# Layer 3 edge stream: the chain to the probabilities one group sooner, rows scaled two groups ahead, four one-hot buffers

## The diff under test

Only layer 3 takes other values; the other layers' order stays. The chain's first step, the score, is made for the chunk after next, behind group 2; the three others for the next chunk stand before group 0 and behind groups 0 and 1. TensorE's part of each step stands behind the second half of its group, the last one (turn_back) too, behind group 2 instead of in the middle of group 3. VectorE scales the rows of group gg + 2 where it scaled those of gg + 1, after the group's second add instead of before it. The one-hot matrices have four buffers instead of three and are built three groups ahead instead of two. TensorE's picks of the own scores move from groups 1 and 2 to groups 0 and 1.

```diff
-    AT = (3, 4, 5, 6) if CS == 32 else (-1, 0, 1, 2)
-    LATE = (NC == 2, NC == 2, NC == 2, False)
+    AT = (2, -1, 0, 1) if NC == 2 else (-1, 0, 1, 2)
+    AHEAD_BY = (2, 1, 1, 1) if NC == 2 else (1, 1, 1, 1)
+    PICK_AT = (0, 1) if NC == 2 else (1, 2)
+    HOTS, SCALED = (4, 2) if NC == 2 else (3, 1)
+    LATE = (NC == 2,) * 4
...
-        oh = room("m_oh", [P, 3, 4, P])
+        oh = room("m_oh", [P, HOTS, 4, P])
...
             def turn_scores(c):
                 pe.wait_ge(S["scored"].sem, S["scored"].at(c + 1))
+                if AHEAD_BY[0] == 2 and c >= 1:
+                    pe.wait_ge(S["probs"].sem, S["probs"].at(c))
...
-                    if c + 1 < NCH:
-                        for k, turn in enumerate(turns):
-                            if AT[k] == i - 1 and LATE[k]:
-                                turn(c + 1)
...
+                    for k, turn in enumerate(turns):
+                        if c + AHEAD_BY[k] < NCH and AT[k] == i - 1 and LATE[k]:
+                            turn(c + AHEAD_BY[k])
+                    if c + 2 < NCH and i in PICK_AT and 8 * PICK_AT.index(i) < chunks[c + 2][1]:
+                        pick_own(c + 2, 8, 8 * PICK_AT.index(i))
...
-                if gg >= 3 and j0 == 0:
-                    dve.wait_ge(S["slot_sums"].sem, S["slot_sums"].at(released(gg - 3)))
+                if gg >= HOTS and j0 == 0:
+                    dve.wait_ge(S["slot_sums"].sem, S["slot_sums"].at(released(gg - HOTS)))
...
-            scale(0)
+            for gg in range(SCALED):
+                scale(gg)
...
-                        scale(gg + 1)
-                        rows_onehot(gg + 2, 0, 2)
+                        if SCALED == 1:
+                            scale(gg + 1)
+                        rows_onehot(gg + HOTS - 1, 0, 2)
                         add_group(c, 2 * i, tiles[1])
-                        rows_onehot(gg + 2, 2, 4)
+                        if SCALED == 2:
+                            scale(gg + 2)
+                        rows_onehot(gg + HOTS - 1, 2, 4)
```

More of the change, by code:

```diff
@@ L1535, in sums @@
                 for k in range(NC):
-                    ins = pe.matmul(pp[:, s % BANKS, k, 0:AW], oh[:, gg % 3, j, :],
+                    ins = pe.matmul(pp[:, s % BANKS, k, 0:AW], oh[:, gg % HOTS, j, :],
                                     rows[:, s % RING, row0[k]:row0[k] + AW], start=True, stop=True)
@@ L1554, in opening @@
                 for k in range(NC):
-                    ins = pe.matmul(pp[:, group % BANKS, k, 0:AW], oh[:, s // 4 % 3, s % 4, :],
+                    ins = pe.matmul(pp[:, group % BANKS, k, 0:AW], oh[:, s // 4 % HOTS, s % 4, :],
                                     rows[:, s % RING, row0[k]:row0[k] + AW], start=True, stop=True, skip_group_check=True)
@@ L1564, in joining @@
                 for k in range(NC):
-                    ins = pe.matmul(pp[:, bass.ds(at, 1), k, 0:AW].rearrange("p a f -> p (a f)"), oh[:, s // 4 % 3, s % 4, :],
+                    ins = pe.matmul(pp[:, bass.ds(at, 1), k, 0:AW].rearrange("p a f -> p (a f)"), oh[:, s // 4 % HOTS, s % 4, :],
                                     rows[:, s % RING, row0[k]:row0[k] + AW], start=False, stop=True, skip_group_check=True)
@@ L1571, in _ @@
             turn_scores(0)
-            if CS == 16 and NCH > 1:
-                pick_own(1, CS)
+            pick_own(1, CS)
             for turn in turns[1:]:
                 turn(0)
+            if AHEAD_BY[0] == 2:
+                turn_scores(1)
             for c, (s0, m) in enumerate(chunks):
@@ L1587, in _ @@
                         sums(gg, 1)
-                    if c + 1 < NCH:
-                        for k, turn in enumerate(turns):
-                            if AT[k] == i - 1 and not LATE[k]:
-                                turn(c + 1)
+                    for k, turn in enumerate(turns):
+                        if c + AHEAD_BY[k] < NCH and AT[k] == i - 1 and not LATE[k]:
+                            turn(c + AHEAD_BY[k])
                     if PAIRS:
@@ L1773, in rows_onehot @@
                 s = gg * 4
-                if gg >= 3 and j0 == 0:
-                    dve.wait_ge(S["slot_sums"].sem, S["slot_sums"].at(released(gg - 3)))
-                dve.tensor_tensor(oh[:, gg % 3, j0:j1, :], iota_row[:, :].unsqueeze(1).to_broadcast([P, j1 - j0, P]),
+                if gg >= HOTS and j0 == 0:
+                    dve.wait_ge(S["slot_sums"].sem, S["slot_sums"].at(released(gg - HOTS)))
+                dve.tensor_tensor(oh[:, gg % HOTS, j0:j1, :], iota_row[:, :].unsqueeze(1).to_broadcast([P, j1 - j0, P]),
                                   g.klo[:, s + j0:s + j1].unsqueeze(2).to_broadcast([P, j1 - j0, P]), ALU.is_equal)
@@ L1816, in chain @@
             def chain(c, at):
[L1818 to L1825, removed]
+                for k, step in enumerate(steps_of):
+                    ahead = c + AHEAD_BY[k]
+                    if AT[k] == at and ahead < NCH:
+                        step(ahead)
+                        if k == 0 and ahead + 1 < NCH:
+                            onehots(ahead + 1)
             onehots(0)
@@ L1830, in _ @@
             score(0)
[L1831 to L1834, removed]
+            onehots(1)
+            if HALVES:
+                own_half(1, 0)
             for step in steps_of[1:]:
                 step(0)
-            if NCH > 1 and CS == 32:
-                onehots(1)
-            for gg in range(2):
+            if AHEAD_BY[0] == 2:
+                score(1)
+                onehots(2)
+            for gg in range(HOTS - 1):
                 rows_onehot(gg, 0, 4)
-            scale(0)
+            for gg in range(SCALED):
+                scale(gg)
             for c, (s0, m) in enumerate(chunks):
-                chain(c + 1, -1)
+                chain(c, -1)
                 for i in range(m // 4):
@@ L1870, in _ @@
                         add(gg, 3, ids)
-                    if HALVES and i == 1 and c + 2 < NCH:
+                    if HALVES and i == PICK_AT[0] and c + 2 < NCH:
                         own_half(c + 2, 0)
-                    chain(c + 1, i)
+                    chain(c, i)
             S["chain"].base += steps[0]
```

## The computation

```python
def _gat_conv(x, src, dst, W, a_src, a_dst, bias, heads, out_ch, n_nodes):
    h = (x @ W).reshape(n_nodes, heads, out_ch)
    alpha_s = jnp.einsum('nhc,hc->nh', h, a_src)
    alpha_d = jnp.einsum('nhc,hc->nh', h, a_dst)
    e = jax.nn.leaky_relu(alpha_s[src] + alpha_d[dst], negative_slope=0.2)
    m = jax.ops.segment_max(e, dst, num_segments=n_nodes)
    ex = jnp.exp(e - m[dst])
    denom = jax.ops.segment_sum(ex, dst, num_segments=n_nodes)
    a = ex / (denom[dst] + 1e-16)
    msg = h[src] * a[:, :, None]
    out = jax.ops.segment_sum(msg, dst, num_segments=n_nodes)
    return out.reshape(n_nodes, heads * out_ch) + bias
...
out1 = _gat_conv(x_norm, src, dst, W1, a_src1, a_dst1, b1, H1, C1, n)
out2 = _gat_conv(x_norm, src, dst, W2, a_src2, a_dst2, b2, H2, C2, n)
x_cat = jax.nn.elu(jnp.concatenate([out1, out2], axis=-1))
unified = x_cat @ Wu + bu
return residual + unified
```

## Where the time went without the edit

| | |
|---|---|
| median of 3 runs | 3879.42 us (3872.1 to 3879.46) |
| the profiled execution's own time | 3878.63 us |
| its span | 3876.7 us |
| VectorE busy, whole span | 2978.9 us (77%) |
| TensorE busy, whole span | 2793.7 us (72%) |
| GpSimd busy, whole span | 2447.0 us (63%) |
| ScalarE busy, whole span | 1776.5 us (46%) |

### Its profile

The page is one execution under the profiler, slowest core; times in us unless marked ns, Lnnn a source line. Parts: engine busy times, 40 slices in busy tenths (PEclk is TensorE's granted clock), DMA queues, the critical chain, the costliest instruction groups (busy, mean ns, idle before and its releaser), DMA issues. The chain is left out here.

```text
span 3876.7 us, 62196 instructions
## 1 busy us (share of the span) xinstructions
PE 2793.7 (72%) x14781; PEld 1869.5 (48%) x14781; DVE 2978.9 (77%) x8260; ACT 1776.5 (46%) x6751; POOL 2447.0 (63%) x2343
## 2 busy tenths in 40 slices
PE   3786777757777754777777547777758587888787
PEld 3564444424544533444454434554434355555555
DVE  8887888857677676677767748888885788888887
ACT  0432233314334343666667424434424366666665
POOL 0774777067777735777776467777741766666632
PEclk9898999956666676666666766666668699999999
DMA  2221111044444433555555144444422777777742
GB/s 70 63 75 51 30 54 41 18 120 139 133 137 138 132 55 99 150 143 148 149 143 134 25 126 137 137 135 140 137 38 102 239 216 213 203 207 209 213 100 77
DMA packets 229356, 472.71 MB, mean 122 GB/s; under 512 B 67882, under 2 KB 119710, under 8 KB 228798
## 3 DMA queue, kind: packets, MB, share of 16 engines
q0 software_dynamic: 116096, 315.14, 31.0%
q1 hardware_dynamic: 112924, 153.66, 12.5%
HBM read 440.49 MB, written 28.11 MB: 121 GB/s over the span
## 5 line engine op out<-in xcount | busy, mean ns | idle before, releaser
L1425 POOL DMA_INDIRECT rows.4<-feats,by_dst_other.1 x464 | 501.0, 1080 | 247.8 <-issue 201.2
L1425 POOL DMA_INDIRECT rows.1<-feats,by_dst_other.1 x464 | 464.3, 1001 | 241.7 <-issue 131.9
L1425 POOL DMA_INDIRECT rows.2<-feats,by_dst_other.1 x464 | 462.5, 997 | 164.6 <-issue 130.4
L392 POOL DMA_INDIRECT by_src_records<-k_rec.1,r_idx.1 x416 | 452.1, 1087 | 174.5 <-issue 123.6
L1425 POOL DMA_INDIRECT rows.3<-feats,by_src_other.1 x440 | 437.2, 994 | 154.8 <-issue 129.3
L1634 ACT ACTIVATE rows.4<-rows.4,xres.1 128x65 f32<-128x65 f32 x1856 | 448.0, 335 | 0.9
L1536 PE MATMUL m_p.3<-rows.3,m_oh.3 128*128 128x260 f32 x880 | 377.8, 578 | 31.2 <-DVE rows.3 L1794 31.1
L1634 ACT ACTIVATE rows.2<-rows.2,e_prob.2 128x33 f32<-128x33 f32 x1856 | 398.0, 315 | 0.0
L1555 PE MATMUL m_p.4<-rows.4,xres.1 128*128 128x264 f32 x1044 | 311.8, 427 | 106.3 <-DVE rows.4 L1794 66.0
L1555 PEld LDWEIGHTS m_p.4<-rows.4,xres.1 128*128 128x128 f32 x1044 | 201.5, 207 | 167.4 <-DVE rows.4 L1794 76.9
L1555 PE MATMUL m_p.2<-rows.2,m_oh.2 128*128 128x272 f32 x522 | 258.1, 595 | 31.2 <-issue 16.5
(11 more groups left out here) (749 smaller groups left out, 6495.8 us busy)
## 6 DMA issues: line engine op xcount, KB each, us to landing
e_line.1<-by_dst_own_row SPq DMA_DIRECT2D x29, 512.0 KB, 4.3
e_line.2<-by_dst_own_row SPq DMA_DIRECT2D x29, 512.0 KB, 4.6
e_line.4<-by_dst_own_row SPq DMA_DIRECT2D x58, 256.0 KB, 5.2
e_line.3<-by_src_own_row SPq DMA_DIRECT2D x27, 512.0 KB, 4.1
r_lows.1<-by_src_low_rows SPq DMA_DIRECT2D x26, 512.0 KB
r_lows.2<-by_dst_low_rows SPq DMA_DIRECT2D x26, 512.0 KB
xres.1<-by_dst_masks SPq DMA_DIRECT2D x232, 48.0 KB
e_mask.2<-by_dst_masks SPq DMA_DIRECT2D x29, 320.0 KB
```

The lines of the kernel that those rows point to most:

```text
L392: pool.indirect_dma_start(out=g.records, out_offset=bass.IndirectOffsetOnAxis(ap=g.idx[:, col:col + 1], axis=0), in_=g.k_rec[:, col, :], i ...
L1425: pool.indirect_dma_start(out=rows[:, s % RING, :], out_offset=None, in_=feats, in_offset=bass.IndirectOffsetOnAxis(ap=g.other[:, s:s + 1] ...
```

## On the chip

The kernel now needs 1.0% more time.

The changed kernel takes 3918.28 us (median of 4 runs, 3911.58 to 3922.29) against 3878.36 us before: a ratio of 1.0105, with a 95% interval of 1.0085 to 1.0124. It is slower by 40 us, where 3836 us was forecast.

What follows compares the result with a forecast made beforehand. VectorE, 87% busy in layer 3, was taken as nearest to a bound; of at most 2.6 us of its waiting a chunk, 1.5 us over 29 chunks saves 43 us, giving 3836 us, between 3800 and 3875.

Steps and rivals of the forecast that it cites:

- Where the time was to come from: Layer 3's stream: VectorE, 87% busy, idles 2.6 us a chunk ahead of its adds, waiting for TensorE's sums.
- The wait that the change removes: TensorE's wait, once a chunk, for the next group's rows to be scaled by VectorE: 2.4 us each, taken off.
- What comes back: VectorE's waiting ahead of its adds in layer 3: at most 2.6 us a chunk, 1.5 us taken, 43 us in all.
- The way to slower: VectorE's first scale of a chunk stands behind eight matmuls at group 2: 0.9 us a chunk more, about 3905 us; chance 0.11.
- The gathers: GpSimd's gathers take 22.2 us a chunk, close behind the 23.0 us floor; the score wants its gathered rows earlier.

## Looking back

### Why the prediction was wrong

**Where the time was to come from.** The prediction took VectorE (87% busy) as the nearest bound. It read VectorE's 51.0 us of idle time ahead of its adds, 2.6 us a chunk, as waiting for TensorE's sums, and TensorE as late because it waits once a chunk for rows that VectorE has yet to scale. Neither reading holds in the trace of the kernel before. TensorE and then VectorE behind one such wait:

```profile
3317.31 1.16 PE L1555 MATMUL m_p.4<-rows.4,xres.1 128*128 128x264 f32 x4 [2.31 <-DVE rows.4 L1794]
3318.31 1.05 PE L1565 MATMUL m_p.4<-rows.4,xres.1 128*128 128x264 f32 x4
...
3317.51 0.69 DVE L1812 TENSOR_TENSOR acc.4<-acc.4,m_p.4 128x528 f32 x1
...
3320.34 0.19 DVE L1726 TENSOR_TENSOR xres.1<-e_of_slot.4,xres.1 96x32 f32<-96x32 f32 x1
3321.25 0.70 DVE L1812 TENSOR_TENSOR acc.4<-acc.4,m_p.4 128x528 f32 x1 [0.72 <-PE m_p.4 L1565]
```

The add at 3317.51 doesn't wait, as in all 19 such places from 3100 to 3600 us. The next one, at 3321.25, is idle for 0.72 us from 3320.53 on, but the sums that it needs had ended at 3319.36. That idle time has the same length behind every "largest", 13.6 us in all, and one of 0.56 us stands behind every "carries", 10.6 us in all; the kernel loads the next group's tile numbers there. And by 3324.43 TensorE waits for VectorE again (0.62 us, for a free bank), so the delay was made up by then. So 24 of the 51 us were no wait for TensorE, and the wait that the change removes held up no add behind it.

**The wait that the change removes.** Forecast: TensorE's wait for scaled rows, 2.4 us a chunk, goes. Right in the main: it fell from 44.8 us in 19.6 chunks to 10.5 us in 18.3, that is by 1.7 us a chunk.

**What comes back.** Forecast: that wait turns into up to 2.6 us less waiting of VectorE, 1.5 us of it taken, 43 us in all. This step failed, and with the wrong sign: VectorE's idle time ahead of its adds rose from 2.6 to 3.7 us a chunk, and 0.8 us (14.8 us in 19 waits) appeared ahead of the rescale, where before the change 0.5 us stood in 20 chunks. The chunk went from 25.62 to 27.05 us. The prediction put what the new order does to TensorE's own queue at nothing, except for turn_back. TensorE works through that queue in order, so a turn that waits holds up the picks and sums behind it: over 500 us it now stood 16.6 us at turn_ends, 16.4 us at turn_back (8.0 before) and 27.5 us ahead of the picks (12.4 before). The Trainium skill, "PSUM — Partial Sum Buffer", section "Engine vs sequencer instructions", says that matmuls start and complete in program order; the trace agrees, with eight picks that stand 0.85 us behind turn_ends, and start at once when they are put ahead of it.

**The main cause.** With the chain a group sooner, VectorE's step "largest" stands ahead of group 0, and TensorE's turn_ends waits for it behind group 0's sums, with the eight picks queued behind. From the end of group 0's sums to the end of the next eight matmuls TensorE needs 8.7 us, the last 3.9 of them at half speed, and VectorE's two adds behind it wait 1.50 and 1.21 us. Put the picks ahead of the turn, so that they run while VectorE is at largest, and the same stretch takes 5.1 us, the adds' wait for these sums falls from 53.1 to 2.5 us in 500 us, and the kernel takes 3864.2 us instead of 3918.3. The same exchange in the kernel before the change makes it slower (3899.3 us against 3877.8), so it mends just what the change broke. The order in which the change puts its own pieces made the loss. Taking the picks away from this turn and leaving them behind the next one doesn't help: the turn behind group 1 then waited 1.4 us, the adds behind it 1.76 and 1.22 us, and the kernel took 3919.0 us. With its order mended the change is worth 12 us (0.31%), and not the 43 that were forecast.

**The second part.** The change also moved the scaling of four slots' rows (1.25 us) from between VectorE's two adds to behind the second. Then the second add comes before TensorE has its sum. With the scaling back between the adds, still two groups ahead, the kernel takes 3896.6 us, 22 us less. The prediction read the scaling ahead as pure gain; with the scaling one group ahead and between the adds the kernel took 3887.6 us although TensorE again waited for rows (26.9 us). The two mends overlap: 54 and 22 us don't add up to the loss of 40, as both take away the same waits of the adds. They weren't tried together.

**The way to slower.** The prediction gave it 11%: VectorE's first scale of a chunk waits for turn_back, 0.9 us a chunk net, 3905 us. The direction came true by another way. The loss was 1.43 us a chunk, and the scaling waited 0.0 us in 74 instances. turn_back did wait for ScalarE's exponential (16.4 us), but its probabilities still came in time for the scaling. The stretch that mattered was two turns earlier in the chain, at turn_ends, which waited for no other engine before and so had no row.

**The gathers.** Forecast: the score wants its rows earlier, and GpSimd's 22.2 us a chunk is a floor close by. No wait of VectorE for gathered rows shows in the steady stream, and 25.05 us a chunk was reached with the same gathers, so they were not in play.

**The clock.** It wasn't in the prediction. The granted clock fell from 0.93 to 0.87 over 3100 to 3600 us: behind the picks and the waits ahead of them TensorE runs four matmuls in 2.10 us instead of 1.13, the 1.2 GHz level instead of 2.4 GHz. The Trainium skill, "TensorE: Matmul & The Clock Gate", section "Part 1: The HAM clock gate (the "warmup" mystery)", says that the slower clock is the default and that activity releases it; the trace agrees, and nine extra matmuls a chunk in the idle places brought the clock back to 0.93 to 0.96. But they brought the time only to 3909.4 us, with 4.4 us of work a chunk added and the half-speed matmuls moved one group on, where the adds waited 1.24 and 1.16 us. With the picks first the clock rose too, to 0.93 to 0.97. So the order of the queue is shown to be the cause, and how much of its cost comes by way of the clock is open.

### What to carry to other kernels

Where a chain of small steps is threaded by hand through two busy engines, ask at each turn what stands behind it in the same in-order queue, and put work that is ready ahead of the turn that may wait: here that one exchange was worth 54 us of 3918. Price a moved step by the stretch from the other engine's result to the next result that this engine owes back, and not by the idle share of an engine. Before a wait is counted as gain, check in the timeline that the engine behind it really stood still for it: an idle time that has the same length in every turn of the loop, and begins when the result is already there, is something else. Moving a step sooner can uncover waits that had no row before, and work between two dependent adds may be what hides the second one's wait.

### What the runs showed of the hardware that was not expected

- Where the kernel loads tile numbers into registers, the engine can be seen idle: TensorE 0.65 us on average ahead of picks (27.5 us in 42 waits), and VectorE 0.8 us on average and 1.12 us at most ahead of the rescale, once only the short steps of "largest" (0.19 to 0.68 us each) stand ahead of it (before the change 0.5 us in 20 chunks). The eight picks behind group 1 show no such idle time.
- TensorE's clock fell to its lower level in a stretch whose single idle times were 0.85, 0.68, 0.65 and 0.64 us, with eight picks of about 0.19 us in between; behind it four matmuls took 2.10, 1.97 and 1.53 us, and then 1.05 us again.
- More matmul work in the same stretch raised the granted clock from 0.87 to about 0.95 and cost nothing in time (3909.4 against 3918.3 us), with 4.4 us of work a chunk, but the half-speed matmuls then came one group later.
